# The first four input transfers in another order on two queues, in a two-layer attention and expert kernel

### What is the reference?

```python
x = x + _L0_xattn_ref(_layernorm(x), ctx_1024, ctx_1024, WQ, WK, WV, WO, bO)
x = x + _L0_ffn_ref(_layernorm(x), rw1, rb1, rw2, rb2, ew1, eb1, ew2, eb2)
x = x + _L1_xattn_ref(_layernorm(x), ctx_1024, ctx_1024, Wq, bq, Wk, bk, Wv, bv, Wo, bo)
x = x + _L1_ffn_ref(_layernorm(x), sim_matrix, gates, q_proj, k_proj, v_proj, o_proj)

# the first attention, where the change acts
q = (Q @ WQ.T).reshape(N, ql, HEADS, DK)      # Q: the normalized x
k = (K @ WK.T).reshape(N, kl, HEADS, DK)      # K, V: the context
v = (V @ WV.T).reshape(N, kl, HEADS, DV)
compat = jnp.einsum('nqhk,nlhk->nhql', q, k) / jnp.sqrt(jnp.float32(DK))
weights = softmax(where(causal, compat, -inf))
return einsum('nhqk,nkhv->nqhv', weights, v) @ WO.T + bO
```

### What was edited?

The K and V weights become the first transfer of SyncE's queue and the input the second; the context becomes the first transfer of ScalarE's queue and the query and output weights the second, both ahead of ScalarE's table load. SyncE's later transfers keep their order.

```diff
         def _(sp):
-            sp.dma_start(ctxc[:], a["ctxT"]).then_inc(ctx_in, 16)
             sp.dma_start(attn[0][:, 0:2 * D], a["attn0"][:, 0:2 * D]).then_inc(kv0_in, 16)
-            sp.dma_start(attn[0][:, 2 * D:], a["attn0"][:, 2 * D:]).then_inc(qo0_in, 16)
+            sp.dma_start(x[:], a["x"]).then_inc(x_in, 16)
             sp.dma_start(small[:], a["small"]).then_inc(small_in, 16)
...
         def _(act):
-            act.dma_start(x[:], a["x"]).then_inc(x_in, 16)
+            act.dma_start(ctxc[:], a["ctxT"]).then_inc(ctx_in, 16)
+            act.dma_start(attn[0][:, 2 * D:], a["attn0"][:, 2 * D:]).then_inc(qo0_in, 16)
             act.wait_ge(ones_set, 3)
             act.activation(table[:], ebase[:], ACT.Exp).then_inc(table_in, 1)
```

### What did one profiled run look like?

The page is one execution under the profiler, slowest core; times in us unless marked ns, Lnnn a source line. Parts: engine busy times, 40 slices in busy tenths (PEclk is TensorE's granted clock), DMA queues, the critical chain, the costliest instruction groups (busy, mean ns, idle before and its releaser), DMA issues.

```text
span 112.2 us, 2451 instructions; the slowest of 8 cores (109.9 to 112.2 us)
## 1 busy us (share of the span) xinstructions
PE 93.8 (84%) x866; PEld 73.5 (66%) x866; DVE 70.3 (63%) x206; ACT 53.6 (48%) x136; POOL 61.2 (55%) x111
## 2 busy tenths in 40 slices
PE   6897968998949989999998769949797599899960
PEld 1296845564418979999686436527795498798860
DVE  4422758244603483568738872438899979899892
ACT  5032190682492976749055076323555123574640
POOL 7572169301786299835899920063438507264670
PEclk9999999999995999999999999999999769999999
DMA  2937899999700000000000000000000000000000
GB/s 80 211 148 127 211 367 242 305 316 355 324 12 6 0 0 0 6 0 0 0 0 6 0 6 0 0 0 0 0 6 0 3 0 0 0 0 0 6 23 23
DMA packets 2765, 7.80 MB, mean 70 GB/s; under 512 B 313, under 2 KB 1473, under 8 KB 2626
## 3 DMA queue, kind: packets, MB, share of 16 engines
q1 hardware_dynamic: 2610, 7.52, 22.0%
q10 hardware_dynamic: 144, 0.13, 0.3%
HBM read 7.52 MB, written 0.13 MB: 68 GB/s over the span
## 4 chain that ended last, share of the span: by engine, by line
PE 48%; DVE 33%; issue 8%; POOL 5%; ACT 3%; DVEq 0%; POOLq 0%
DVE neg_max L474 8%; PE banks L1186 6%; PE banks L1041 5%; PE banks L78 4%; PE banks L79 3%; PE banks L1025 3%; PE banks L80 3%; PE banks L967 3%; PE banks L1032 3%; PE banks L1070 2%; DVE qkv L688 2%; PE banks L1079 2%; PE banks L1012 2%; POOL rstd L329 2%; DVE x_res L716 2%
## 5 line engine op out<-in xcount | busy, mean ns | idle before, releaser
L334 POOL TENSOR_TENSOR proj_qkv_low<-proj_qkv,proj_qkv_high 128x384 fp32r<-128x384 f32 x16 | 15.8, 1013 | 4.0 <-ACT proj_qkv_high L771 4.0
L78 PE MATMUL banks<-proj_qkv_high,tT_high 128*128 128x256 f32 (+1 forms) x40 | 13.8, 345 | 2.2 <-DVE qkv L688 2.0
L79 PE MATMUL banks<-proj_qkv_low,tT_high 128*128 128x256 f32 (+1 forms) x40 | 12.7, 318 | 0.0
L810 ACT ACTIVATE probs<-banks 128x512 f32<-128x512 f32 x16 | 8.3, 604 | 9.3 <-PE banks L1041 9.3
L80 PE MATMUL banks<-proj_qkv_high,tT_low 128*128 128x256 f32 (+1 forms) x40 | 12.6, 316 | 0.0
L328 POOL TENSOR_SCALAR rstd<-mv 128x1 f32<-128x1 f32 x8 | 1.8, 225 | 19.0 <-DVE mv L439 19.0
L474 DVE TENSOR_REDUCE neg_max<-banks 128x16 f32<-128x2048 f32 x4 | 9.2, 2290 | 4.5 <-PE banks L1041 4.5
L78 PEld LDWEIGHTS banks<-proj_qkv_high,tT_high 128*128 128x128 f32 x40 | 8.2, 206 | 2.9 <-DVE qkv L688 2.4
L967 PE MATMUL banks<-warm 128*128 128x512 bf16 x28 | 9.2, 416 | 1.1 <-POOL warm L345 1.1
L901 ACT ACTIVATE scaled<-banks,ex 128x384 f32<-128x384 f32 (+1 forms) x11 | 5.8, 530 | 7.8 <-PE banks L80 7.8
L1186 PE MATMUL banks<-ew,hidden 128*128 128x128 f32 x64 | 8.3, 277 | 0.5 <-ACT vaug L786 0.5
(11 more groups left out here) (205 smaller groups left out, 253.3 us busy)
## 6 DMA issues: line engine op xcount, KB each, us to landing
proj_qkv<-in_proj_qkv SPq DMA_DIRECT2D x4, 768.0 KB, 14.4
ew<-in_ew SPq DMA_DIRECT2D x4, 512.0 KB, 8.7
proj_o<-in_proj_o SPq DMA_DIRECT2D x1, 1024.0 KB, 18.5
attn<-in_attn SPq DMA_DIRECT2D x1, 384.0 KB, 11.0
attn<-in_attn SPq DMA_DIRECT2D x2, 128.0 KB, 4.0
rows<-in_rows SPq DMA_DIRECT2D x1, 140.0 KB, 7.5
x_res<-in_x ACTq DMA_DIRECT2D x1, 128.0 KB, 3.2
ctx<-in_ctxT SPq DMA_DIRECT2D x1, 128.0 KB, 3.0
```

The costliest lines, as they stand in the source:

```text
L78: pe.matmul(out, ah, bh, start=first, stop=False)
L79: pe.matmul(out, ah, bl, start=False, stop=False)
L334: pool.tensor_tensor(l, whole, f32(h), ALU.subtract).then_inc(w_low, 1)
L810: act.activation(probs[b][:, j], G[b][:, j, :].rearrange("p (q s) -> p q s", s=S), ACT.Exp, scale=SCALE).then_inc(exp_r, 1)
```

### How fast was the old version?

| what | value |
|---|---|
| time, median of 3 runs | 114.22 us (114.17 to 114.46) |
| time of the profiled execution | 113.94 us, its span 112.2 us |
| spans of the eight cores | 109.9 to 112.2 us |
| busy share of the span | PE 84%, DVE 63%, POOL 55%, ACT 48% |
| chain that ended last | PE 48%, DVE 33%, issue 8%, POOL 5%, ACT 3% |
| issue of the four transfers | x 0.72 (ScalarE); context 0.73, K and V weights 1.16, query and output weights 1.63 (SyncE) |
| chain of waits from 3.47 us on | masks 1.87, V projection 1.21, turn of the input 0.21, K projection 1.71, query projection 1.55 us |
| first use of the K and V weights | ScalarE 5.37, TensorE 5.33 us |
| bytes moved | 309 GB/s at 2.5 to 3 us, 88 and 44 GB/s at 3.5 to 4 and 4 to 4.5, 303 GB/s at 4.5 to 5 |

### What was predicted before the run?

The prediction took TensorE's program order at the start to bound the kernel. It summed 114.2 us, plus 1.0 for the later turn, minus 0.1 for earlier weights, to 115.1 us, range 114.3 to 115.7.

### Did it help?

Run time went up by 1.1%.

The changed kernel took 115.65 us in the median of 22 executions (113.95 to 119.46), the kernel before 114.1 us in the median of its 22 beside them. The ratio is 1.0111, with a 95% interval of 1.0077 to 1.0145: 1.1% slower, about 1.3 us.

A forecast was written before the change was run, and what follows sets the result against it.

The forecast's parts named there:

- The chain at the start runs through TensorE's program order: Start of kernel: mask matmuls, V projection, turn, K and query projections bound it on TensorE; transfer waits at most hundredths of a microsecond.
- the K and V weights' earlier landing frees at most 0.1 us: V projection, starting at 5.33 us: masks hold TensorE until about then, so earlier weights free at most about 0.1 us.
- The input has 0.29 us of slack: Before the turn at 6.13 us: the normalized tile was ready at 5.84, leaving the input only 0.29 us.
- In second place the input lands at 5.0 to 5.3 us: SyncE's queue at the start: the input, now second transfer, was expected at 5.0 to 5.3 us instead of 3.9.
- the turn is 0.8 to 1.1 us later: Turn of the normalized input on TensorE: start at about 6.9 to 7.2 us instead of 6.13, delaying TensorE and VectorE work.
- The sum, 114.2 + 1.0 - 0.1: Whole kernel: 114.2 us plus 1.0 for the later turn, minus 0.1 for earlier weights, giving 115.1 us.
- The rival: Start of kernel: input lands at 4.35 us, turn waits 0.14, earlier weights repay it: 114.2 us; within 0.3% given 0.21.

### Why was the prediction right, and where its terms were off?

The forecast was a slowdown to 115.1 us, with a range of 114.3 to 115.7. The kernel took 115.65 us (ratio 1.0111, 1.3 us more), just inside the range.

The main cause is shown: the input became the second transfer of its queue, landed later, and TensorE waited for its turn, the transposition of the normalized input. The first statistics of the input on VectorE began at 4.72 us in the mean of 16 cores instead of 3.78, and the turn followed them after 1.97 to 1.99 us on each. With the input put back ahead of the K and V weights, and everything else as changed, the ratio to the kernel before was 1.0016 (0.9948 to 1.0084), and the mean span of a core was 111.12 us against 111.19 beside it. With the old queues and only the issue of the input held back by 0.73 us, the kernel was 5.3% slower.

Step by step:

- *The chain at the start runs through TensorE's program order, and the K and V weights' earlier landing frees at most 0.1 us.* Right in the median: the first matmul of the V projection started at 5.13 us against 5.17, since the matmuls that write the mask hold TensorE till then. On three of the eight cores before it had started at 5.33 to 5.56, but there the turn came no later than 6.22, which the changed kernel hardly reaches on any core. The 0.1 us should not have been in the sum: once the turn waits for the input, an earlier V projection only makes TensorE's wait longer.
- *The input has 0.29 us of slack, read from the slowest core.* Right in kind, but 0.11 us too large: the weight load of the turn follows the end of the normalization by that much wherever it waits for it. That leaves 0.18 us on that core, and the mean of the eight is 0.19. It softens a small delay: with the query weights alone moved to ScalarE's queue the input was used 0.41 us later, the turn came 0.23 us later, and the ratio was 1.0032 (0.9969 to 1.0094).
- *In second place the input lands at 5.0 to 5.3 us.* Too late for the mean core, and too narrow. It was in use at 4.22 to 5.47 us, after 5.0 on 5 of 16 cores only. The estimate took the K and V weights' delay in the old second place, on one core; they were in use there at 3.8 us on one core and at 5.6 on another. On the slowest core of each of the two profiles the input was in use at 5.47 and 5.25 us, near the estimate, which had been read from a slowest core as well. Against the shift of 1.1 to 1.4 us that was forecast stands 0.94 in the mean.
- *So the turn is 0.8 to 1.1 us later, and all behind it moves with it.* The turn moved by 0.75 us in the mean, the first maximum by 0.67, the mean span of a core by 0.80. This term was sized too large for the mean core.
- *The sum, 114.2 + 1.0 - 0.1.* It came near in part by luck: one term was too large for the mean core, and one effect was left out. The metric takes the slowest of eight cores, so the unevenness of the landing enters it, and so does the granted clock. Leaving out the three of 50 executions in which a core's mean clock was under 0.9, 21 of 184 cores of the changed kernel had a mean granted clock under 0.945 and took 113.95 us where the others took 111.60; of the kernel before 4 of 192. Such a core was the slowest in 15 of 23 executions, before in 3 of 24. The two errors almost cancelled.
- *The rival, that the second place costs only its later issue and the earlier weights give that back, for 114.2 us.* The input did land at about 4.4 us or earlier on 7 of 16 cores, as that rival had it; the other nine, and the slowest among eight, decide. The rival had the DMA engines nearly idle from 3.5 to 4.5 us, as one core before showed; a landing 0.94 us later in the mean, for an issue 0.44 us later, says that this gap could not simply be used.

The Trainium skill ("DMA: Bandwidth & Descriptors", section "Latency and other measured facts") puts the access latency of HBM at 0.2 us on average and 2 us under high load, and calls it the largest part of a transfer's fixed cost. The traces agree in so far as the time of a transfer is not fixed: the input's 128 KB took from issue to first use 2.5 us on one core with the input put back in first place, and 4.3 us on one core of the changed kernel. Whether the latency of HBM made that difference was not measured.

What stays open: why more cores lose more of their clock later in the kernel when it starts later. Two cores of one execution, about 0.1 us apart at 26 us and both idle on TensorE for 1.61 us ahead of 33.1 us, went on at 1.2 and at 2.4 GHz, and ended at 113.6 and 110.2 us. In the changed kernel the late wait itself is not the place: with two idle matmuls in it the query projection behind it ran at full speed on all eight cores (1.06 us), and the ratio was still 1.0167 (1.0077 to 1.0258). With the issue of the input held back it is one of the places: the query projection took 1.69 to 1.92 us on 4 of 8 cores with the issue 0.73 us later, and 1.49 to 1.92 us on all 8 with it 1.65 us later. That makes these two kernels a test of the direction and not of the size. The link between a late input and a mean clock under 0.945 is a count (4 of 192 cores before, 21 of 184 changed, 10 and 13 of 32 with the issue held back, but 2 of 32 with the two idle matmuls), not a mechanism that was isolated. Nor was it isolated where in the DMA system the input is held up behind transfers issued before it.

### What carries over to other kernels?

Give the first place in a queue to the transfer with the longest path of small steps behind it, not to the one that the first matmul needs: here the input has 1.98 us of statistics and normalization before TensorE can turn it, while the weights are used as they land, behind masks that hold TensorE anyway. Read a landing time off all cores before it goes into a sum, with its range: when the time is that of the slowest of eight cores, the late end of the range is what the kernel pays.

### What did the runs show of the hardware?

- In the first microseconds, with the other transfers on their way, the input landed later by more than its issue was delayed. Issued at 0.72 us the input was in use after 3.06 us in the mean; at 1.45 us, with the same queues, after 4.60 us; at 2.37 us after 5.54 us. A delay of 0.73 us in the issue became one of 2.27 us. In the changed kernel, in second place on the other queue, 0.44 us became 0.94.
- Place in a queue is not all: first in its queue and issued at 0.72 us in both, the input was in use at 3.78 us in the mean with nothing behind it on ScalarE's queue, and at 4.20 us with the query weights issued behind it there at 1.16 us (8 cores of one execution each). SyncE's later transfers were issued about 0.5 us earlier there too, so which of the two held it up stays open.
- TensorE can run at half its speed right behind a late input, and the row of the granted clock does not show all of it. With the issue held back by 0.73 us the K projection took 1.92 us on core 3 and 1.06 on core 4, both with a granted clock of 1.00 from 6 to 15 us. In the kernel before, the slowest core's K projection took 1.92 us too, with 1.06 on four others. The Trainium skill ("TensorE: Matmul & The Clock Gate", Part 1) says that the monitor of activity does not start anew with the kernel, so the place at which the clock changes differs by run. These rows agree in kind: the same instructions, in the first 10 us, ran at either speed. How the monitor stood on each core was not measured.
- Two cores of one execution that stood within about 0.1 us of each other at 26 us ended 3.4 us apart, at mean granted clocks of 0.940 and 0.984.
